# Relative indices of the edge sums: made by VectorE instead of ScalarE, with the visit table's fields reordered

## The diff under test

VectorE makes `drel` in the feature sums too, with a subtraction in place of ScalarE's activation with a bias; the semaphores `s_rel` and `s_relf` go. VectorE therefore loads three fields (twelve values) of the table for each block instead of one field (four values), and ScalarE loads one instead of three. The fields of the table are put in another order, so that what each engine loads lies side by side, and `tbase` changes its sign.

```diff
@@ the fields, and ScalarE's part of the feature sums
-            lim = [(0, PAD_C), (0, PAD_C), (0, NT - 1), (0, NT - 1), (1, NG), (0, PAD_C)]
+            lim = [(1, NG), (0, PAD_C), (0, NT - 1), (0, NT - 1), (0, PAD_C), (0, PAD_C)]
...
-            def relative(c, t, m):
-
-                act.wait_ge(s_relf, 1)
-                act.sem_inc(s_relf, -1)
-                act.activation(drel[:, m, :], dst_s[:, ds(c, GC)], ACT.Identity, bias=tbase[:, ds(t, 1)]).then_inc(s_rel, 1)
-
-            def features(n, m, c, c2, t2):
+            def features(n, m, c):
 
                 act.wait_ge(s_e1f, 1)
                 act.sem_inc(s_e1f, -1)
                 act.copy(eparts[:, m, 0, :, :], e16a[:, ds(c, SC), :]).then_inc(s_e1, 1)
-                if n is None or n + 2 < NV:
-                    relative(c2, t2, (m + 2) % 4)
...
-            all_visits(act, 0, 3, features)
+            all_visits(act, 5, 6, features)
...
@@ VectorE, edge network
-                    return v.tensor_scalar(drel[:, n2, :], dst_s[:, ds(c, GC)], tbase[:, ds(t, 1)], None, ALU.add)
+                    return v.tensor_scalar(drel[:, n2, :], dst_s[:, ds(c, GC)], tbase[:, ds(t, 1)], None, ALU.subtract)
...
-                all_visits(v, 1, 5, visit)
+                all_visits(v, 0, 4, visit)
...
@@ VectorE, feature sums
+                def relative(c, t, m):
+                    return v.tensor_scalar(drel[:, m, :], dst_s[:, ds(c, GC)], tbase[:, ds(t, 1)], None, ALU.subtract)
+
...
-                def visit(n, m, before):
-
-                    if n is None or n >= 3:
-                        linked(1)
-                        if n is None or n + 3 < NV:
-                            v.sem_inc(s_relf, 3 if n == 3 else 1)
-                    v.wait_ge(s_rel, 1)
-                    v.sem_inc(s_rel, -1)
+                def visit(n, m, c2, t2, before):
+
+                    def has(k):
+                        return n is None or 0 <= n + k < NV
+
+                    links = has(-3) + (has(-1) and has(1))
+                    if links:
+                        linked(links)
                     v.tensor_tensor(otile[:, m, :, :], drel[:, m, :].unsqueeze(1).broadcast_to([P, P, GC]),
                                     itiles[:, :, :], ALU.is_equal).then_inc(s_oh, 1)
-                    if n is None or n >= 2:
+                    if has(-2):
                         multiplied()
                         summed(before, (m + 2) % 4).then_inc(s_v, 1)
+                    if has(2):
+                        relative(c2, t2, (m + 2) % 4).then_inc(s_v, 1)
 
                 v.sem_inc(s_e3f, VR)
                 v.sem_inc(s_e1f, VR)
-                v.sem_inc(s_relf, VR)
-                all_visits(v, 3, 4, visit)
+                t1 = v.value_load(visit_tab[0:1, 0:1, 3, 3:4].rearrange("o b w -> o (b w)"), min_val=0, max_val=NT - 1)
+                c1 = v.value_load(visit_tab[0:1, 0:1, 3, 0:1].rearrange("o b w -> o (b w)"), min_val=0, max_val=PAD_C)
+                link(v.tensor_copy(drel[:, 0, :], dst_s[:, 0:GC]))
+                link(relative(c1, t1, 1))
+                all_visits(v, 1, 4, visit)
```

More of the change, by code:

```diff
@@ L321, in gnn @@
         s_cum = sem("s_cum")
-        s_rel = sem("s_rel")
-        s_relf = sem("s_relf")
         s_ones = sem("s_ones")
@@ L630, in _ @@
             with pool.Fori(0, NV // 4) as i:
-                four = [(m, c) for m, (c,) in enumerate(visits(pool, i, 0, 1))]
+                four = [(m, c) for m, (c,) in enumerate(visits(pool, i, 5, 6))]
                 residues(four[0:2])
                 residues(four[2:4])
-            residues([(m, c) for m, (c,) in enumerate(visits(pool, NV // 4, 0, 1))][0:NV % 4])
+            residues([(m, c) for m, (c,) in enumerate(visits(pool, NV // 4, 5, 6))][0:NV % 4])
             pool.wait_ge(s_last, 1)
@@ L923, in visit @@
                     edge_rows(c, m)
-            for m, (c,) in enumerate(visits(act, 0, 0, 1)):
-                edge_rows(c, m)
-            all_visits(act, 5, 6, visit)
+            for m, (g1,) in enumerate(visits(act, 0, 0, 1)):
+                edge_rows(act.snap((g1 - 1) * GC), m)
+            all_visits(act, 4, 5, visit)
             gru()
@@ L1348, in spread @@
                     lo, ng = load_range(v, t)
-                    link(v.tensor_scalar(itile[:, :], iota_h[:, 0:P], tbase[:, ds(t, 1)], None, ALU.subtract))
+                    link(v.tensor_scalar(itile[:, :], iota_h[:, 0:P], tbase[:, ds(t, 1)], None, ALU.add))
                     with v.Fori(0, ng) as g:
@@ L1381, in total, with visit @@
                     return v.tensor_tensor(sums, sums, red[:, m % 2, :], ALU.add)
-                def visit(n, m, c2, t2, before, g1):
+                def visit(n, m, g1, c2, t2, before):
                     def has(k):
@@ L1441, in edge_net @@
                 for k in (NV - 2, NV - 1):
-                    before = visits(v, (k + 2) // 4, 1, 5)[(k + 2) % 4][2]
+                    before = visits(v, (k + 2) // 4, 0, 4)[(k + 2) % 4][3]
                     link(summed(k))
@@ L1619, in visit_table @@
                 link(v.tensor_tensor(row_g, iota_h[0:1, 0:VW], back, ALU.subtract))
-                v.tensor_scalar(field(4), at(row_g, 0), 1.0, float(NG), ALU.add, ALU.min)
+                v.tensor_scalar(field(0), at(row_g, 0), 1.0, float(NG), ALU.add, ALU.min)
                 v.tensor_scalar(field(1), at(row_g, 2), float(GC), float(PAD_C), ALU.mult, ALU.min)
-                v.tensor_scalar(field(5), at(row_g, 4), float(GC), float(PAD_C), ALU.mult, ALU.min)
-                v.tensor_scalar(field(0), at(row_g, 0), float(GC), float(PAD_C), ALU.mult, ALU.min)
+                v.tensor_scalar(field(4), at(row_g, 4), float(GC), float(PAD_C), ALU.mult, ALU.min)
+                v.tensor_scalar(field(5), at(row_g, 0), float(GC), float(PAD_C), ALU.mult, ALU.min)
                 v.tensor_scalar(field(2), at(tiles, 2), -1.0, None, ALU.add)
@@ L1704, in _ @@
             v.tensor_scalar(iota_h[:, :], cidx[:, 0:WC], -1.0, None, ALU.add)
-            v.tensor_scalar(tbase[:, :], cidx[:, 0:NTP], float(-P), float(P), ALU.mult, ALU.add)
+            v.tensor_scalar(tbase[:, :], cidx[:, 0:NTP], float(P), float(-P), ALU.mult, ALU.add)
             v.tensor_scalar(neg_base[:, :], cidx[:, 0:NTP], float(-WT * P), float(WT * P), ALU.mult, ALU.add)
@@ L1805, in linked @@
                     v.sem_inc(s_v, -links)
-                def visit(n, m, before):
-                    if n is None or n >= 3:
-                        linked(1)
-                        if n is None or n + 3 < NV:
-                            v.sem_inc(s_relf, 3 if n == 3 else 1)
-                    v.wait_ge(s_rel, 1)
-                    v.sem_inc(s_rel, -1)
+                def visit(n, m, c2, t2, before):
[4 more added lines that the diff above has]
+                        linked(links)
                     v.tensor_tensor(otile[:, m, :, :], drel[:, m, :].unsqueeze(1).broadcast_to([P, P, GC]),
                                     itiles[:, :, :], ALU.is_equal).then_inc(s_oh, 1)
-                    if n is None or n >= 2:
+                    if has(-2):
                         multiplied()
                         summed(before, (m + 2) % 4).then_inc(s_v, 1)
+                    if has(2):
+                        relative(c2, t2, (m + 2) % 4).then_inc(s_v, 1)
                 v.sem_inc(s_e3f, VR)
                 v.sem_inc(s_e1f, VR)
-                v.sem_inc(s_relf, VR)
-                all_visits(v, 3, 4, visit)
+                t1 = v.value_load(visit_tab[0:1, 0:1, 3, 3:4].rearrange("o b w -> o (b w)"), min_val=0, max_val=NT - 1)
[3 more added lines that the diff above has]
+                all_visits(v, 1, 4, visit)
                 linked(1)
                 for k in (NV - 2, NV - 1):
-                    (before,) = visits(v, (k + 2) // 4, 3, 4)[(k + 2) % 4]
+                    before = visits(v, (k + 2) // 4, 1, 4)[(k + 2) % 4][2]
                     multiplied()
```

## The program it belongs to

```python
# sums by destination, over all 200000 edges
deg  = segment_sum(ones, dst, N)
esum = segment_sum(edge_attr_16, dst, N)

# last layer
x = concatenate([h[src], h[dst], edge_attr_32], axis=-1)
y = relu(x @ W1.T + b1)
messages = y @ W2.T + b2
agg = segment_sum(messages, dst, N)
```

## Where the time went without the edit

| | |
|---|---|
| median of 3 runs | 4843.37 us (4843.27 to 4846.68) |
| the profiled execution | 4846.68 us, span 4844.9 us, mean granted clock 0.706 |
| feature sums, first to last comparison | 51.4 to 423.6 us |
| edge network, first to last mask | 2731.2 to 4736.8 us |
| busy in the span | PE 68%, DVE 58%, POOL 42%, ACT 20% |
| busy from 120 to 180 us | DVE 33.66, POOL 40.13, ACT 26.43, PE 22.68 us of 60 |

### One profiled run, no edit

One profiled execution on the slowest core, in us unless ns is written; L12 is line 12 of the kernel. 1 busy time (PEld: TensorE's weight loads), 2 busy tenths in 40 slices (PEclk: granted clock), 3 DMA queues, 4 the chain that ended last, 5 costly groups with the idle time before them and its releaser, 6 DMA issues. The chain is left out here.

```text
span 4844.9 us, 94234 instructions
## 1 busy us (share of the span) xinstructions
PE 3314.3 (68%) x24444; PEld 2514.0 (52%) x24445; DVE 2787.2 (58%) x7137; ACT 965.0 (20%) x2120; POOL 2056.7 (42%) x2644
## 2 busy tenths in 40 slices
PE   3332687887769799899989545555555566666666
PEld 2222233333359699798989433443444444444445
DVE  6557788777755534212322355555666666666775
ACT  2442124666620212100011100000000000000002
POOL 4667300000000311111111477777777777777770
PEclk6555899888889999999999655555555555555558
DMA  3000001111135144454444222232322333333330
GB/s 144 0 0 1 9 27 45 55 59 60 60 140 198 52 153 146 146 173 160 172 160 153 60 64 65 67 70 67 70 70 72 72 74 73 74 77 72 77 77 18
DMA packets 173524, 403.61 MB, mean 83 GB/s; under 512 B 47902, under 2 KB 109481, under 8 KB 172809
## 3 DMA queue, kind: packets, MB, share of 16 engines
q1 hardware_dynamic: 52409, 259.35, 15.1%
q10 hardware_dynamic: 69360, 91.59, 6.8%
q0 software_dynamic: 51680, 51.82, 6.0%
HBM read 359.52 MB, written 43.07 MB: 83 GB/s over the span
## 5 line engine op out<-in xcount | busy, mean ns | idle before, releaser
L706 POOL DMA_INDIRECT scr<-ptable,src_i x1566 | 1521.9, 972 | 481.5 <-issue 398.3
L675 POOL COPY late<-late 128x256 f32<-128x256 f32 (+1 forms) x65 | 25.9, 398 | 1926.7 <-POOLq L673 1926.7
L1051 PE MATMUL ps_front<-scr,arena 128*128 128x192 bf16 x7203 | 611.7, 247 | 67.6 <-PEq L1049 67.6
L1160 PE MATMUL ps_front<-stat_w,scr 128*128 128x392 fp8e4 x2064 | 491.9, 368 | 219.5 <-PEq L1164 193.9
L1051 PEld LDWEIGHTS ps_front<-scr,arena 128*128 128x128 fp8e4 x7203 | 600.4, 98 | 77.5 <-issue 75.4
L921 ACT ACTIVATE arena<-arena 128x384 f32<-128x384 f32 x309 | 161.6, 523 | 1859.5 <-ACTq L920 1859.5
L973 PE MATMUL ps_front<-arena 128*128 (+1 forms) x930 | 176.5, 362 | 436.1 <-PEq L971 436.1
L1672 DVE TENSOR_TENSOR scr<-scr,late 128x384 bf16<-128x384 f16 x1024 | 362.1, 354 | 168.8 <-DVEq L1671 162.5
L973 PE MATMUL ps_back<-arena 128*128 x924 | 175.3, 362 | 399.9 <-PEq L971 399.9
L1160 PEld LDWEIGHTS ps_front<-stat_w,scr 128*128 128x128 bf16 x2064 | 186.9, 104 | 487.9 <-issue 448.3
L1051 PE MATMUL ps_front<-arena 128*128 128x192 bf16 x4802 | 405.7, 247 | 22.4 <-PEq L1049 22.4
(11 more groups left out here) (341 smaller groups left out, 4889.2 us busy)
## 6 DMA issues: line engine op xcount, KB each, us to landing
arena<-a_dram SPq DMA_DIRECT2D x245, 784.0 KB, 4.3
arena<-low_dram ACTq DMA_DIRECT2D x309, 192.0 KB, 3.3
a_dram<-arena SPq DMA_DIRECT2D x49, 784.0 KB, 3.3
arena<-in_e32g ACTq DMA_DIRECT2D x309, 96.0 KB
scr<-ptable,src_i POOLq DMA_INDIRECT x1566
arena<-in_e16p SPq DMA_DIRECT2D x1, 13387.5 KB, 35.2
x<-in_x_nm SPq DMA_DIRECT2D x1, 1664.0 KB, 8.3
out_nm<-x SPq DMA_DIRECT2D x1, 1664.0 KB
```

What stands on the lines that cost most here:

```text
L706: pool.indirect_dma_start(grow[:, g % RING, j, :], None, ptable, bass.IndirectOffsetOnAxis(ap=src_i[:, g * GC + j:g * GC + j + 1], axis=0) ...
L1051: last = pe.matmul(ps_z[b % 2][:, 0:3 * H], amat[b][:, i, :], hsp[k % 2][:, i, :], start=(i == 0), stop=(i == NT - 1))
L1160: return pe.matmul(bank_w[i][:, 0:WC], oh_lo[u][:, j, :], oh_hi[u][:, j, :], **{"start": False, "stop": False, **flags})
```

## Expected

The prediction took VectorE to pace the edge sums; 0.38 us lost at each block's head less 0.18 us gained inside, over 77 blocks, made 15 us, nothing counted elsewhere. It forecast 4858 us, range 4842 to 4875 us.

## Timing with the edit

Slower: a run takes 0.82% more time than it did.

| | before | after |
|---|---|---|
| median | 4843.71 us (4843.27 to 4846.68, 4 runs) | 4883.17 us (4882.41 to 4884.47, 4 runs) |
| profiled execution, span | 4846.68 us, 4844.9 us | 4881.64 us, 4879.8 us |
| mean granted clock | 0.706 | 0.707 |

The ratio is 1.0082, with a 95% interval of 1.0069 to 1.0094: slower by 39.5 us, where 15 us were forecast. The two profiled executions stand 34.9 us apart in their spans.

What follows compares the result with a forecast made beforehand.

Steps and rivals of the forecast that it cites:

- That VectorE sets the pace of the feature sums: Edge sums at the start, 51 to about 424 us: VectorE paces, 1.03 us a visit inside a block; ScalarE and GpSimd wait.
- The price of the load: Head of each block: VectorE loads twelve register values instead of four, about 63 ns each, 849 ns, 0.51 us more.
- The sum for the stage: Edge sums at the start: 0.38 - 0.18 = 0.20 us slower a block, 15 us over 77 blocks.
- The head of a block: First visit of each block of four: costs 0.38 us more, with the relative operation itself hidden under the register load.
- The semaphore instructions that went: VectorE loses three semaphore instructions a visit; at a block's head this gives back about 0.2 us.
- the later issue of the load: Block head: a cost of some 0.07 us, which the prediction worded as later issue of the relative operation.
- the other three visits: Inside a block: 0.49 us instead of 0.55 from sum to next comparison, gaining 0.06 us each, 0.18 us a block.
- That nothing else moves: Outside the edge sums: nothing counted for the edge network, and nothing returned by the loads ScalarE is freed of.
- The strongest way to the other side: Edge sums: short operation starts at once, each visit saves 0.13 us, head costs only 0.3 us; 4836 us. No separate chance.

## Looking back

### Why the prediction was wrong

**The main cause of the outcome.** The changed kernel is 39.5 us slower by the medians and 34.9 us in the two profiled spans. Of the 34.9 us, 14.7 lie in the feature sums, and 14.2 in a loop that the diff doesn't touch: the one over the first four tiles of the adjacency build. The 14.7 come from the longer register loads, twelve values instead of four for each block of four visits: loaded in the kernel before, with nothing else changed, they lengthened the stage by 38.9 us, and the rest of the change gave 24.2 us of it back. The 14.2 come from where the loop's code lies. The change puts about 14 more instructions (by the count executed before the loop) ahead of it in VectorE's program. The loop, some 300 instructions long (327 are executed in each turn but the first), then fetches code at each of its three returns: 19 packets of code came while it ran instead of 3. At the first return the branch took 3.0 us instead of 0.3 us, the register load behind it 3.2 us instead of 2.1 us, and VectorE stood idle for 6.57 us instead of 2.79 us. The three returns make 11.1 of the 14.2 us; the rest is spread over the loop's turns. With about 21 instructions, most of them never executed, put into the kernel before, it took 4866.7 us instead of 4846.9, with the same 6.57 us; with about 69 put into the changed kernel, it took 4868.8 us, with 2.81 us. The remaining 6 us are 1.3 us at the start of the feature sums, 0.7 us between them and the build, 2.8 us over the later, sparse tiles of the build and 1.2 us behind it; what makes them was not settled.

**That VectorE sets the pace of the feature sums: right.** What was added to its path came out of the stage unshortened. Loading twelve values in the kernel before and using four of them lengthened the stage by 38.9 us, against 77 x 0.51 = 39 us.

**The price of the load, about 849 ns for twelve values, worked out from four and sixteen: right.** The trace has 849 ns.

**The sum for the stage, 15 us: 14.7 us measured, but its two terms were both too large, and the misses cancelled, which was luck.** The head of a block was to cost 0.38 us and cost 0.23 us (1.99 instead of 1.76 us). The semaphore instructions that went gave back 0.21 us there, where 0.2 was forecast (the trace has two fewer a visit, not the three that were counted), and the later issue of the load took 0.05 us, where 0.07 was forecast. What was missing is the 0.12 us by which the next instruction followed the load sooner (50 instead of 167 ns, medians); why it did was not settled. Inside a block the other three visits were to give back 0.18 us and gave back 0.04 us: the operation took 0.30 us in two of the three visits and 0.23 us in the third, where 0.22 us from the edge network was taken for all. Of the 308 operations, the 154 that start within 0.12 us of the start of one of GpSimd have a median of 299 ns, the other 154 one of 227 ns, though GpSimd is at work beside nearly all of them. The short look at the edge network could not show that. That the common start is the cause was not tried.

**That nothing else moves: the step that failed.** The forecast had 15 us for the feature sums and nothing for the rest; the rest took 20 us of the 34.9, with 14.2 in the one loop. The forecast took the change of one stage for the change of the program. Only the instructions that run were counted, and not that a change in their number moves all later code of the same engine. It named the edge network as the only other place touched, rightly unchanged (2005.5 us before and after), and had no term for loops. The strongest way to the other side was also looked for in the same stage alone, and its 4836 us lay below the lower end of the range, 4842. With the loop back in its place, by the 69 instructions put in, the changed kernel's 4868.8 us lie inside the forecast range, which ended at 4875.

**What could have been read beforehand.** The kernel before shows a loop on the pacing engine with a long body and a return of 0.3 us, and a queue of code with 46 packets. Neither says how close the loop is to losing its place, nor what a return would then cost: the three returns of this loop take 0.3 us each there. So the 14 us could hardly be forecast; a rival on it, with a wide bound, could have been named. The Trainium skill, "Runtime: NRT & Kernel Launch", section "Instruction fetch mechanics", describes that mechanism: an instruction memory of 32 KiB for most engines, filled in blocks of 16 KiB (256 instructions), and a taken branch whose target is outside of the two blocks held has to wait for a fetch. The runs agree with it in what they can show: the same loop loses 3.8 us a return after a shift of about 21 instructions and nothing after one of about 257, and the one taken branch over some 250 instructions waited 2.8 us.

### What to carry to other kernels

Work moved to the engine that paces a stage brings its registers along: here an operation of 0.2 to 0.3 us with two run-time addresses gave time back by itself (24.2 us over the stage, most of it at the heads of the blocks: two semaphore instructions a visit went with it), and the eight more values loaded a block took 38.9 us, so that the move lost.
After a change of any size to an engine's program, compare the returns of its long loops and the packets of the code queue before and after; if they moved, shift the code by some never executed instructions, and judge the change with both placements, or a placement will be taken for the effect of the idea.

### What the runs showed of the hardware

- A long loop's return can depend on where its code lies: 0.3 us from branch to next instruction in four kernels with the same loop of some 300 instructions (before, as it is, with the longer load, and shifted by about 257; the changed one shifted by about 69), and 3.0 and 3.1 us at the first return in two (the changed one, and before shifted by about 21). Each of the latter fetched 15 or 16 packets more of code than the kernel before, and 19 instead of 3 while the loop ran. A single taken branch took 0.2 us over 16 instructions and 2.8 us over 252.
- A register load of VectorE from SBUF takes 343 ns for 4 values, 849 for 12 and 1102 for 16, and holds its sequencer for all of that time.
- The same 128x6 operation takes 0.23 or 0.30 us in the feature sums (medians by visit); it is the longer one where an operation of GpSimd starts within 0.12 us of it (154 of 308). That this is the cause was not tried.
